# A gated cross-attention and expert feed-forward layer on eight cores: another order of PE's steps, the causal mask added by VectorE, feed-forward rows without GpSimd

**Profiler page.** How to read it: one execution, slowest core, us unless ns; L and a number is a source line. 1 busy time by engine, 2 the same in 40 slices (tenths; PEclk the granted TensorE clock), 3 DMA queues, 4 the chain that set the end, 5 groups by cost and what they waited for, 6 DMA issues and landing times.

```text
span 130.2 us, 2358 instructions; the slowest of 8 cores (124.1 to 130.2 us)
## 1 busy us (share of the span) xinstructions
PE 106.7 (82%) x930; PEld 87.9 (67%) x930; DVE 56.9 (44%) x185; ACT 44.0 (34%) x87; POOL 39.1 (30%) x59
## 2 busy tenths in 40 slices
PE   6749989888889889973849999583959999988781
PEld 2138677766667557742638799582859999888671
DVE  3278143350505365297010064286056433964362
ACT  0302424725263834617260102156012221471500
POOL 7000280242915609604756000003021250024210
PEclk9999999999999999999555599999655799999999
DMA  2999982000000000000000000000000000020002
GB/s 59 232 274 308 330 275 57 6 3 0 5 0 0 0 5 3 5 0 3 0 0 5 0 0 0 0 0 0 5 0 0 0 0 0 8 81 0 0 0 81
DMA packets 5227, 5.67 MB, mean 44 GB/s; under 512 B 864, under 2 KB 4832, under 8 KB 5216
## 3 DMA queue, kind: packets, MB, share of 16 engines
q1 hardware_dynamic: 3984, 4.07, 10.3%
q10 hardware_dynamic: 1232, 1.45, 3.8%
HBM read 5.00 MB, written 0.52 MB: 42 GB/s over the span
## 4 chain that ended last, share of the span: by engine, by line
PE 68%; ACT 9%; issue 6%; DMA 5%; DVE 5%; POOL 2%; POOLq 1%; SPq 0%; ACTq 0%
PE psum L334 20%; PE psum L344 12%; PE psum L362 8%; PE psum L492 6%; PE psum L410 6%; PE psum L388 6%; DMA cin<-in_ctxT 5%; ACT scratch L577 5%; PE psum L393 3%; PE psum L473 2%; PE psum L500 2%; ACT scratch L620 2%; PE psum L418 1%; DVE scratch L808 1%; POOL scratch L887 1%
## 5 line engine op out<-in xcount | busy, mean ns | idle before, releaser
L899 POOL TENSOR_TENSOR h_lo<-scratch,h_hi 128x512 fp32r<-128x512 f32 x7 | 8.9, 1277 | 44.7 <-DVE h_hi L812 44.7
L887 POOL TENSOR_SCALAR_AFFINE_SELECT scratch<-scratch 128x256 f32<-128x256 f32 x32 | 12.0, 409 | 27.2 <-ACT scratch L577 27.2
L620 ACT ACTIVATE scratch<-psum,bi_sb 128x256 f32<-128x256 f32 x32 | 12.9, 475 | 18.0 <-PE psum L334 18.0
L731 DVE TENSOR_REDUCE maxima<-psum 128x2 f32<-128x256 f32 x16 | 6.7, 421 | 25.9 <-PE psum L393 25.9
L577 ACT ACTIVATE scratch<-psum 128x768 f32<-128x768 f32 x16 | 12.1, 809 | 7.4 <-PE psum L418 7.4
L362 PE MATMUL psum<-w_hi,h_hi 128*128 128x256 f32 x32 | 9.8, 307 | 4.7 <-issue 3.2
L388 PE MATMUL psum<-k,q 32*128 32x128 f32 (+1 forms) x128 | 11.2, 353 | 2.7 <-ACT scratch L577 2.0
L492 PE MATMUL psum<-scratch,v_ones 128*32 128x128 f32 (+1 forms) x128 | 8.2, 380 | 4.2 <-POOL scratch L887 2.3
L388 PEld LDWEIGHTS psum<-k,q 32*128 32x128 f32 x128 | 7.5, 184 | 6.0 <-ACT scratch L577 4.0
L334 PE MATMUL psum<-aT_hi,wb_hi 128*128 128x256 f32 x32 | 9.8, 308 | 2.0 <-DVE aT_lo L761 1.5
L732 DVE TENSOR_REDUCE maxima<-psum 128x2 f32<-128x512 f32 x16 | 10.9, 681 | 0.0
(11 more groups left out here) (110 smaller groups left out, 223.4 us busy)
## 6 DMA issues: line engine op xcount, KB each, us to landing
wi_in<-in_wiT SPq DMA_DIRECT2D x2, 512.0 KB, 13.4
w_in<-in_w2T SPq DMA_DIRECT2D x1, 1024.0 KB, 15.8
xin<-in_x SPq DMA_DIRECT2D x2, 256.0 KB, 6.5
cin<-in_ctxT SPq DMA_DIRECT2D x2, 256.0 KB, 8.2
wb_in<-in_bT ACTq DMA_DIRECT2D x1, 512.0 KB, 12.4
out<-x SPq DMA_DIRECT2D x4, 128.0 KB, 1.7
wk<-in_wkT ACTq DMA_DIRECT2D x1, 256.0 KB, 5.4
wq<-in_wqT ACTq DMA_DIRECT2D x1, 256.0 KB, 7.7
```

The source lines that it names most:

```text
L620: last = nc.scalar.activation(dst[:, j, :], ps_of(fill)[:, j * SEQ:(j + 1) * SEQ], ACT.Relu, bias=bi_sb[:, c:c + 1])
L887: p_.affine_select(out=blk, in_=blk, pattern=[[0, T], [1, P]], compare_op=ALU.is_ge, fill=0.0, base=0, channel_multiplier=-1).then_inc(mas ...
L899: p_.tensor_tensor(h_lo[:, slots_of(n), :], hidden[:, n % HSLOTS], h_hi[:, slots_of(n), :], ALU.subtract).then_inc(h_ready, 1)
```

**Timings so far.**

- time, median of 3 runs: 132.16 us (130.45 to 133.35)
- time of the profiled execution: 131.96 us
- span of its slowest core (core 5): 130.2 us
- spans of the eight cores: 124.1 to 130.2 us
- mean granted TensorE clock, core 5: 0.907
- busy: PE, VectorE, ScalarE, GpSimd: 106.7, 56.9, 44.0, 39.1 us

**Reference program.**

```python
def attention(q, k, v, wq, wk, wv, wo):          # 16 heads of 16, 256 tokens, width 256
    scores = einsum('bhqd,bhkd->bhqk', xq, xk) / sqrt(16)
    scores = where(tril(ones(256, 256)), scores, -inf)
    attn = softmax(scores)
    return (attn @ xv) @ wo.T

def ffn(h, wi, bi, wo, bo, lora_A, lora_B, gate_w, gate_b):   # D_FF 1024, 8 experts, rank 16, top 2
    scores = softmax(h @ gate_w.T + gate_b)
    top_v, top_i = top_k(scores, 2)
    out = 0
    for e in range(8):
        gate = (top_i == e).sum(-1) * top_v.sum(-1)
        inter = h @ wi.T + bi + (h @ lora_A[e].T) @ lora_B[e].T
        out += gate * (relu(inter) @ wo.T + bo)
    return out

x = x + tanh(g_xattn) * attention(layernorm(x), ctx, ctx, ...)
x = x + tanh(g_ffn) * ffn(layernorm(x), ...)
```

**Patch.** PE's steps are listed outright in a new order, and the lists of ScalarE and VectorE follow it. In attention the mask is no longer added by matmuls with an identity: VectorE adds a float32 mask to the scores, scales by -1 and takes the minimum in one operation for each slot and each half of the tokens, writing the sum back to PSUM. In the feed-forward ScalarE's relu is kept for up1 alone; VectorE computes max(up2, -bi) + relu1 from PSUM, ScalarE adds bi and rounds (h_hi), and VectorE takes the rest (h_lo), all by chunk of 256 columns; down waits by chunk. GpSimd has no part in these rows. The weights are split in smaller pieces, and the warm-up has 16 matmuls in place of 10.

```diff
-WARM_UP = 10
+WARM_UP = 16
...
 STEPS = [
-    ("k", 0), ("xT", 0), ("v", 0, 0), ("q", 0), *attention_steps(),
-    ("base", 0, 0), ("oT", 1, 0), ("oT", 1, 1), ("base", 0, 1), ("nT", 1), ("base", 0, 2), ("wo", 1), ("base", 0, 3),
-    ("aT", 0), ("up1", 0, 0), ("up1", 0, 1), ("up2", 0, 0), ("up1", 0, 2), ("up2", 0, 1), ("down", 0, 0),
-    ("x2T", 1), ("lga", 1), ("up1", 0, 3), ("up2", 0, 2), ("down", 0, 1), ("up2", 0, 3), ("base", 1, 0), ("down", 0, 2),
-    ("base", 1, 1), ("aT", 1), ("down", 0, 3), ("base", 1, 2),
-    ("up1", 1, 0), ("up1", 1, 1), ("up2", 1, 0), ("up1", 1, 2), ("up2", 1, 1), ("base", 1, 3), ("down", 1, 0), ("up1", 1, 3),
-    ("up2", 1, 2), ("down", 1, 1), ("up2", 1, 3), ("down", 1, 2), ("down", 1, 3),
+    ("k", 0), ("xT", 0), ("v", 0, 0), ("q", 0), ("v", 0, 1), ("S", 0), ("xT", 1), ("S", 1), ("mT", 0), ("ST", 0), ("k", 1),
+    ("S", 2), ("mT", 1), ("AV", 0), ("ST", 1), ("mT", 2), ("q", 1), ("S", 3), ("AV", 1), ("ST", 2), ("v", 1, 0), ("v", 1, 1),
+    ("S", 4), ("mT", 3), ("AV", 2), ("ST", 3), ("mT", 4), ("S", 5), ("AV", 3), ("ST", 4), ("oT", 0, 0), ("oT", 0, 1),
+    ("S", 6), ("mT", 5), ("nT", 0), ("AV", 4), ("ST", 5), ("wo", 0), ("S", 7), ("mT", 6), ("AV", 5), ("mT", 7), ("ST", 6),
+    ("ST", 7), ("x2T", 0), ("AV", 6), ("base", 0, 0), ("lga", 0), ("AV", 7), ("base", 0, 1), ("oT", 1, 0), ("oT", 1, 1),
+    ("base", 0, 2), ("nT", 1), ("aT", 0), ("wo", 1), ("up1", 0, 0), ("base", 0, 3), ("up1", 0, 1), ("up1", 0, 2),
+    ("up2", 0, 0), ("up2", 0, 1), ("up2", 0, 2), ("up1", 0, 3), ("x2T", 1), ("down", 0, 0), ("up2", 0, 3), ("lga", 1),
+    ("down", 0, 1), ("base", 1, 0), ("base", 1, 1), ("down", 0, 2), ("down", 0, 3), ("aT", 1), ("base", 1, 2),
+    ("base", 1, 3), ("up1", 1, 0), ("up1", 1, 1), ("up1", 1, 2), ("up2", 1, 0), ("up2", 1, 1), ("up1", 1, 3), ("up2", 1, 2),
+    ("up2", 1, 3), ("down", 1, 0), ("down", 1, 1), ("down", 1, 2), ("down", 1, 3),
...
             def down(b, i):
                 n, banks = PAIRS * b + i, len(DOWN_BANKS[b])
-                pe.wait_ge(w2_split, 2)
-                if n == LAST_PAIR:
-                    pe.wait_ge(last_h_ready, 1)
-                else:
-                    pe.wait_ge(h_ready, n + 1)
+                pe.wait_ge(w2_split, 4)
                 if i == 0:
                     for k in range(banks):
                         wait_free(pe, ("result", b, k))
-                for t in range(T):
-                    dst = result(b, t)
-                    for j in range(2):
-                        slot, c = slots_of(n).start + j, 2 * i + j
+                for j in range(2):
+                    slot, c = slots_of(n).start + j, 2 * i + j
+                    pe.wait_ge(h_ready, c + 1 + CHUNKS * b)
+                    for t in range(T):
                         for k, (a, w) in enumerate(((h_hi, 0), (h_hi, 1), (h_lo, 0))):
-                            last = mm(dst, a[:, slot, t * P:(t + 1) * P], w2[w][:, c, :],
+                            last = mm(result(b, t), a[:, slot, t * P:(t + 1) * P], w2[w][:, c, :],
                                       start=(c == 0 and k == 0 and t < banks), stop=True, skip_group_check=True)
-                    if i == PAIRS - 1 and t + banks >= T:
-                        last.then_inc(full_sem(("result", b, t % banks)), 1)
+                        if c == CHUNKS - 1 and t + banks >= T:
+                            last.then_inc(full_sem(("result", b, t % banks)), 1)
...
-                        mm(dst, q[rows, m, t * P:(t + 1) * P], k[rows, m, 0:(t + 1) * P], start=(t == 1), stop=False,
-                           skip_group_check=True)
-                for j in range(SLOTS):
-                    fill = ("S", n, j // 2)
-                    edge = score_banks(fill)[:, j % 2, :].rearrange("p (n w) -> p n w", w=P)[:, 0:3:2, :]
-                    last = mm(edge, ident_b[:], causal[:].to_broadcast([P, T, P]), start=False, stop=True, skip_group_check=True)
-                    if j % 2 == 1:
-                        last.then_inc(full_sem(fill), 1)
+                        last = mm(dst, q[rows, m, t * P:(t + 1) * P], k[rows, m, 0:(t + 1) * P], start=(t == 1), stop=True,
+                                  skip_group_check=True)
+                        if t == 0 and j % 2 == 1:
+                            last.then_inc(full_sem(fill), 1)
...
-            def relu(kind, b, i):
-                fill, n = (kind, b, i), PAIRS * b + i
-                wait_full(act, fill)
-                if n == 0 and kind == "up1":
+            def gate_tanh():
+                act.wait_ge(small_loaded, 16 * NSMALL)
+                nc.scalar.activation(tanh_g[:], gates[:], ACT.Tanh).then_inc(tanh_ready, 1)
+
+            def relu(b, i):
+
+                fill, n = ("up1", b, i), PAIRS * b + i
+                if n == 0:
                     act.wait_ge(small_loaded, 16 * NSMALL)
                     wait_full(act, ("AV", NG - 1))
-                if n >= 2:
-                    act.wait_ge(hidden_ready, n - 1)
-                dst = (relu1 if kind == "up1" else relu2)[:, n % 2]
+                if n >= HSLOTS:
+                    wait_taken(act, ("up2", *divmod(n - HSLOTS, PAIRS)))
+                wait_full(act, fill)
                 for j in range(2):
                     c = 2 * i + j
-                    last = nc.scalar.activation(dst[:, j, :], ps_of(fill)[:, j * SEQ:(j + 1) * SEQ], ACT.Relu, bias=bi_sb[:, c:c + 1])
+                    last = nc.scalar.activation(relu1[:, n % HSLOTS, j, :], ps_of(fill)[:, j * SEQ:(j + 1) * SEQ], ACT.Relu,
+                                                bias=bi_sb[:, c:c + 1])
                 last.then_inc(taken_sem(fill), 1)
+
+            def h_high(b, i):
+
+                n = PAIRS * b + i
+                if n >= HSLOTS:
+                    wait_down(act, n - HSLOTS)
+                for j in range(2):
+                    c = 2 * i + j
+                    act.wait_ge(hidden_ready, CHUNKS * b + c + 1)
+                    nc.scalar.activation(h_hi[:, slots_of(n).start + j, :], hidden[:, n % HSLOTS, j, :], ACT.Identity,
+                                         bias=bi_sb[:, c:c + 1]).then_inc(h_hi_ready, 1)
...
-                    at = slice(2 * half * SLOT, 2 * (half + 1) * SLOT, SLOT)
-                    v.tensor_reduce(maxima[n % 2][:, 0, at], ps[:, :, 0:P], AX.X, ALU.max, negate=True)
-                    v.tensor_reduce(maxima[n % 2][:, 1, at], ps[:, :, P:EDGE], AX.X, ALU.max, negate=True).then_inc(taken_sem(fill), 1)
+                    for i in range(2):
+                        j = 2 * half + i
+                        for t in range(T):
+                            lo, hi = (0, P) if t == 0 else (P, EDGE)
+                            last = v.tensor_tensor_reduce(out=ps[:, i, lo:hi], in0=ps[:, i, lo:hi], in1=causal[:, EDGE - P - hi + lo:SEQ],
+                                                          scale=-1.0, scalar=-MASKED, op0=ALU.add, op1=ALU.min,
+                                                          accum_out=maxima[n % 2][:, t, SLOT * j:SLOT * j + 1])
+                    last.then_inc(taken_sem(fill), 1)
...
             def hidden_rows(b, i):
+
+                fill, n = ("up2", b, i), PAIRS * b + i
+                wait_full(dve, fill)
+                if n >= HSLOTS:
+                    dve.wait_ge(h_ready, 2 * (n - HSLOTS + 1))
+                for j in range(2):
+                    c = 2 * i + j
+                    last = v.scalar_tensor_tensor(out=hidden[:, n % HSLOTS, j, :], in0=ps_of(fill)[:, j * SEQ:(j + 1) * SEQ],
+                                                  scalar=minus_bi[:, c:c + 1], in1=relu1[:, n % HSLOTS, j, :], op0=ALU.max,
+                                                  op1=ALU.add)
+                    last.then_inc(hidden_ready, 1)
+
+            def biases():
+                dve.wait_ge(small_loaded, 16 * NSMALL)
+                link(v.tensor_scalar(bo2[:], bo2[:], 2.0, None, ALU.mult))
+                link(v.tensor_scalar(minus_bi[:], bi_sb[:], -1.0, None, ALU.mult))
+
+            def h_low(b, i):
                 n = PAIRS * b + i
-                wait_taken(dve, ("up2", b, i))
-                if n >= HSLOTS:
-                    dve.wait_ge(h_ready, n - HSLOTS + 1)
-                v.tensor_tensor(hidden[:, n % HSLOTS], relu1[:, n % 2], relu2[:, n % 2], ALU.add).then_inc(hidden_ready, 1)
-                dve.wait_ge(hidden_ready, n + 1)
-                if n >= HSLOTS:
-                    wait_down(dve, n - HSLOTS)
-                v.tensor_copy(h_hi[:, slots_of(n), :], hidden[:, n % HSLOTS]).then_inc(h_hi_ready, 1)
-                if n == LAST_PAIR:
-                    dve.wait_ge(h_hi_ready, n + 1)
-                    v.tensor_tensor(h_lo[:, slots_of(n), :], hidden[:, n % HSLOTS], h_hi[:, slots_of(n), :],
-                                    ALU.subtract).then_inc(last_h_ready, 1)
+                for j in range(2):
+                    c = 2 * i + j
+                    dve.wait_ge(h_hi_ready, CHUNKS * b + c + 1)
```

(167 more changed lines are left out.)

58 lines of the change are left out of this document (13 added, 45 removed).

**Forecast.** The prediction took the kernel as bound by PE where the change acts, with PE also standing still for other engines. Its terms, 4.3 + 3 - 2 + 4 + 2 = 11.3 us, took 132.2 to 121 us, range 115.5 to 126.5.

**After the run.** The edit saved 13.1% of the run time.

The changed kernel takes 114.75 us (113.19 to 115.99, 4 runs) against 131.73 us on the same chip; the ratio is 0.8694, with a 95% interval of 0.8465 to 0.8923. Its profiled execution took 115.99 us, with a span of 114.3 us on the slowest core (core 3, clock 0.910); the spans run from 106.4 to 114.3 us.

The account below looks back on a forecast made before the run.

Parts of the forecast that it names:

- the hidden rows: Feed-forward: the waits for the first batch's rows shrink, worth 2 us.
- the tail: End of the feed-forward: GpSimd's subtraction leaves the chain and all up2 run before the four downs, worth 4 us.
- the exps: Attention: exps hold 4.9% of the chain, 6.4 us; the new order gives PE other work and hides about 3 us.
- what widens the range downwards: Whole kernel: fewer gaps may keep the granted clock up; no size was given.
- 4.3 us in all; that goes: Attention: PE's mask matmuls, 3.3% of the chain, are removed and their 4.3 us are saved in full.
- 3.1 us a group: Attention: VectorE's masked maxima take about 3.1 us for each group, against 2.2 us for the four reductions before.
- 2 us of new waits: Attention: three mT steps stand close behind their S and wait for VectorE's longer maxima, a loss of 2 us.
- about 3 of those 6.4 us to be hidden: Attention: PE gets more work between ST and the next S, hiding about 3 us of the chain's 6.4 us of exps.
- the prediction's net for attention: Attention: 4.3 us for the mask plus 3 us of exps hidden, minus 2 us of new waits, 5.3 us.
- 6 us for the tail and the first batch's waits: Feed-forward: 4 us from the tail plus 2 us from the waits of the first batch's rows.

**Why the prediction was right in its direction and wrong in its size.**

**The main cause is the new order of the steps.** The prediction forecast 11.3 us, from 132.2 to 121 us, with a range from 115.5 us; the kernel takes 114.75 us, 17 us less than before. Put alone on the kernel before, with the mask still on PE and the old feed-forward rows, the order gives 114.88 us, a ratio of 0.8655 (0.8584 to 0.8727). Undone alone in the changed kernel, it leaves 128.23 us. Both of these runs carry the warm-up along: 16 matmuls with the new order, 10 with the old. By the first products, 3.6 us behind 10 and 2.0 us behind 16, the warm-up holds about 1.6 us of the gain, an estimate. The order alone cut PE's idle time from 6.2 to 2.1 us in attention and from 10.5 to 5.1 us after it. The other two parts nearly cancel: in the new order the new rows gain 4.8 us (119.52 to 114.75; 4.0 us by the two fastest executions of each) and the moved mask loses 4.9 us (109.81 to 114.75).

**The step that failed most: waits of PE for which the sum had no term.** The prediction counted the hidden rows, the tail and the exps. PE also waited twice for the low part of the transposed normalised rows (3.4 us), once for that of the experts' first products aT (1.5 us), and once, at AV of group 6, for GpSimd's masked exps (2.3 us). The waits view of the kernel before showed all of these 7.2 us, and the sum put them at nothing. The new order puts AV of group 6, the output projection and a down where PE stood still. With the order alone the same waits are 0.5, 0 and 0.3 us (medians of the eight cores). With the new order only behind the last transposed scores, and the weights split in the smaller pieces and all else as before, the kernel took 121.40 us, 10.6 us less, and the part of the time from there on fell from 62.0 to 52.7 us. In the whole change it fell by 14.7 us, to 47.3. PE's idle time there, from 10.5 to 0.8 us, is 9.7 of them, and the granted clock rose from 0.86 to 0.95. By an estimate from these rows, at 0.86 a stretch of 62.0 us loses at most 8.7 us and at 0.95 one of 47.3 us at most 2.4, so the clock can hold the other 5.0; that share was not isolated. The forecast named the clock as what widens the range downwards, gave it no term, and cut the range too near for it.

**The mask: "4.3 us in all; that goes" was the wrong term.** The 32 matmuls did go, but they were not worth their time. With the mask put back on PE the changed kernel took 109.81 us, its attention 41.0 us in place of 45.0. VectorE needs 2.63 us for a group where the reductions took 1.95, and the steps that wait for it stand close behind: mT of the last group waited 1.8 us. On cores whose clock was 1.00 throughout, attention took 41.6 us with the mask moved (one core, and one core with the old feed-forward rows) and 41.0 us with it on PE, with 5.0 and 2.1 us of idle PE, so the waits give back all that the matmuls took and 0.7 us more. The rest of the 4.0 us, about 3.3, came with the clock: its median in attention is 0.90 against 1.00. With 32 matmuls of zeros added beside the moved mask PE had the work back and the kernel took 113.71 us, not 118.5 or more. The zeros cost 2.6 us of attention at a full clock (44.2 against 41.6 us), and the clock, 0.965 in place of 0.90, paid for them. The prediction's 3.1 us a group and 2 us of new waits were near (2.63 us, and 3.0 us more idle PE). What it did not ask is whether PE's matmuls were what kept PE busy. Of the 4.9 us about 1 us lies behind PE's last matmul, and its cause stays open.

**The waits behind exps: "about 3 of those 6.4 us to be hidden" came out, but not as it was reasoned.** The 6.4 us are the exps' share of the chain and not idle time of PE: PE waited 2.0 us for exps in five waits, and its idle time in all of attention was 6.2 us. With the order alone 4.1 us of it were hidden, 2.0 of them at AV of group 6; the wait for exps fell to 0.8 us. Attention, from the first S to the last ST, fell from 48.1 to 41.0 us with the order alone, and to 45.0 us in the whole change, because of the mask. Some 1.9 us of each fall is work that now stands in front of the first S or behind the last ST. So where the prediction's net for attention was 5.3 us, the whole change shows 3.1 us, of which little more than 1 us is saved. PE's first S also came 1.5 us earlier (median 14.9 us against 16.4 us), although 1.0 us of values now stands in front of it; the first products behind the longer warm-up account for 1.6 us, and no term of the sum held this.

**The rows of the feed-forward were right in kind and somewhat too high.** The prediction gave 6 us for the tail and the first batch's waits, and the new rows gave 4 to 4.8 us in the new order, all of it in the later part. The chain's 1.29 us of GpSimd and the waits around it are gone.

The Trainium skill, "TensorE: Matmul & The Clock Gate", section "What's actually happening", says that the array's clock is passed in full or in half by how busy PE has been of late. The traces agree: the granted clock stands at 0.50 or at 1.00 (1.2 or 2.4 GHz). In the changed kernel it fell at about 20 us on seven of eight cores, behind 5 us in which PE was busy for 4.07 to 4.20 us, and with the zeros, where PE was busy for 4.53 to 4.70 us, it did not. The traces do not settle when exactly it falls, since one core in eight kept 1.00 behind the same pauses.

**What to carry to other kernels.**

When the profile shows PE at 80 to 90% with waits of 0.5 to 2.4 us scattered over it, price the order of its steps first: list each wait with its releaser, and look for independent work that can stand there; here that gave 13%, the longer warm-up included. An engine's share of the chain is not the time that PE stands still for it; take that from the waits view. Work taken from PE is worth its time only where PE is not about to wait for the engine that takes the work over, and the waits it opens can cost again through the granted clock. Test each part of a mixed change alone: here one of three was a loss of 4.9 us hidden in a gain of 17.

**What was not expected of the hardware.**

An add of the mask with an accumulated minimum, from PSUM to PSUM, costs 0.38 us for 256 columns and 0.25 us for 128 from start to start, though its records (465 and 324 ns, and 141 ns for the accumulator) add up to more. A price worked out from records, as in the prediction, is too high wherever they overlap: the nearest two-input rows have records of 424 and 283 ns, and those of 128 columns follow one another at 0.20 us.

VectorE's sum of two relus from SBUF took 0.69 us alone and 1.69 us while GpSimd's subtraction ran, in the kernel before:

```profile
115.04 0.69 DVE L808 TENSOR_TENSOR scratch<-scratch 128x512 f32<-128x512 f32 x1 [0.91 <-ACT scratch L620]
...
116.40 1.69 DVE L808 TENSOR_TENSOR scratch<-scratch 128x512 f32<-128x512 f32 x1 [0.21 <-ACT scratch L620]
```

```profile
116.27 1.28 POOL L899 TENSOR_TENSOR h_lo<-scratch,h_hi 128x512 fp32r<-128x512 f32 x1 [8.76 <-DVE h_hi L812]
```

The sum that started at 116.40 us ended 0.54 us behind GpSimd's operation of 116.27 us. The Trainium skill, "SBUF — State Buffer", section "Who interferes with whom", says that a VectorE instruction with two SBUF inputs contends with a GpSimd instruction that reads SBUF, and these rows agree. With the new order alone on the kernel before, the rounding that follows the sum also rose, from a mean of 426 ns to 786 ns: three of its eight ran beside GpSimd's subtraction and took 1.38 to 1.39 us, the other five 0.43 us. It has one SBUF input, so it is not what that sentence is about. The changed kernel has no GpSimd operation left beside these rows.
